# Scratch work ahead of the maximum and value matmuls in each slot of an attention and FFN kernel

**Profile.** How to read it: one execution, slowest core, us unless ns; L and a number is a source line. 1 busy time by engine, 2 the same in 40 slices (tenths; PEclk the granted TensorE clock), 3 DMA queues, 4 the chain that set the end, 5 groups by cost and what they waited for, 6 DMA issues and landing times.

```text
span 568.4 us, 9719 instructions
## 1 busy us (share of the span) xinstructions
PE 545.3 (96%) x3690; PEld 488.1 (86%) x3690; DVE 385.2 (68%) x778; ACT 323.1 (57%) x623; POOL 282.6 (50%) x171
## 2 busy tenths in 40 slices
PE   3899899999999999999999999999999999999995
PEld 2557789898999989899899989999899988989894
DVE  6996787677766777776667677666566777675322
ACT  4657466566575646657554755756455664636341
POOL 4697936739175472927457390845638192000000
PEclk9989999999999999999999999999999999999998
DMA  8021220000001000100001010110001000010000
GB/s 206 21 58 33 58 42 2 20 18 20 20 8 32 19 20 20 38 20 1 19 20 38 20 20 19 24 29 6 20 19 39 20 20 20 6 33 1 20 1 18
DMA packets 11150, 15.25 MB, mean 27 GB/s; under 512 B 1408, under 2 KB 8352, under 8 KB 11104
## 3 DMA queue, kind: packets, MB, share of 16 engines
q1 hardware_dynamic: 11104, 14.63, 11.3%
HBM read 5.05 MB, written 1.05 MB: 11 GB/s over the span
## 4 chain that ended last, share of the span: by engine, by line
PE 91%; DVE 6%; ACT 1%; issue 1%; DMA 1%; POOL 0%; DVEq 0%; POOLq 0%
PE pv_ps L768 37%; PE score_ps L754 10%; PE score_ps L755 10%; PE max_ps L709 10%; PE scratch_ps L682 8%; PE scratch_ps L885 2%; PE scratch_ps L688 2%; PE scratch_ps L896 2%; PE scratch_ps L690 2%; PE scratch_ps L789 2%; PE scratch_ps L689 2%; PE scratch_ps L791 1%; PE scratch_ps L790 1%; PE max_ps L717 1%; DVE neg_max L975 1%
## 5 line engine op out<-in xcount | busy, mean ns | idle before, releaser
L768 PEld LDWEIGHTS pv_ps<-v_one,probs 128*128 128x128 f32 x2048 | 267.6, 191 | 22.3 <-issue 1.3
L768 PE MATMUL pv_ps<-v_one,probs 128*128 128x65 f32 x2048 | 256.2, 268 | 0.0
L975 DVE TENSOR_REDUCE neg_max<-max_ps 128x1 f32<-128x512 f32 x256 | 173.1, 686 | 71.9 <-PE max_ps L709 66.3
L546 ACT ACTIVATE probs<-score_ps 128x512 f32<-128x512 f32 x256 | 152.3, 595 | 120.8 <-PE score_ps L755 117.0
L754 PE MATMUL score_ps<-q_split,k_hi 128*128 128x512 f32 x256 | 121.0, 472 | 0.0
L755 PE MATMUL score_ps<-q_hi,k_lo 65*128 65x512 f32 x256 | 101.2, 395 | 0.0
L709 PE MATMUL max_ps<-k_hi,q_split 128*128 128x512 f32 x237 | 93.8, 400 | 1.7 <-DVE neg_max L975 1.7
L453 POOL TENSOR_TENSOR rotated<-raw 128x1280 f32<-128x1280 f32 x12 | 27.9, 2322 | 109.0 <-ACT v_one L512 109.0
L968 DVE TENSOR_TENSOR q_split<-scratch_ps,q_hi 64x512 fp32r<-64x512 f32 x62 | 42.8, 690 | 19.5 <-ACT q_hi L526 18.9
L709 PEld LDWEIGHTS max_ps<-k_hi,q_split 128*128 128x128 f32 x237 | 44.7, 190 | 12.7 <-DVE neg_max L975 2.7
L461 POOL TENSOR_TENSOR rms_rs<-sum_eps,minus_half 128x20 f32<-128x20 f32 x15 | 53.1, 3543 | 1.2
(11 more groups left out here) (117 smaller groups left out, 652.5 us busy)
## 6 DMA issues: line engine op xcount, KB each, us to landing
q_split<-q_hi SPq DMA_DIRECT2D x32, 256.0 KB, 3.0
out_tok<-x SPq DMA_DIRECT2D x5, 256.0 KB, 3.4
out<-out_tok SPq DMA_DIRECT2D x4, 256.0 KB, 3.5
xn_t<-w_proj SPq DMA_DIRECT2D x1, 576.0 KB, 7.4
h<-x SPq DMA_DIRECT2D x2, 256.0 KB, 4.2
o_tok<-wo SPq DMA_DIRECT2D x1, 512.0 KB, 3.3
q_hi<-max_row SPq DMA_DIRECT2D x31, 4.0 KB
o_tok<-qweights SPq DMA_DIRECT2D x1, 384.0 KB, 5.7
```

The lines of the kernel that those rows point to most:

```text
L546: nc.scalar.activation(probs[s // NT % 2][:, s % NT, :], score_ps[s % 2][:], ACT.Exp).then_inc(exp_done, 1)
L768: last = nc.tensor.matmul(pv_ps[hd % 2][:, c * 65:(c + 1) * 65], probs[hd % 2][:, kc, c * P:(c + 1) * P], v_one[slot][:, kc, :], start=(kc ...
L975: nc.vector.tensor_reduce(neg_max[slot][:, s:s + 1], max_ps[s % 2][:], AX.X, ALU.max, negate=True).then_inc(max_done, 1)
```

**Old kernel.**

| what | value |
|---|---|
| median of 3 runs | 570.1 us |
| profiled execution, time / span | 570.16 / 568.4 us |
| granted TensorE clock, mean | 0.994 |
| TensorE busy | 545.3 us (96%) |
| VectorE / ScalarE / GpSimd busy | 385.2 (68%) / 323.1 (57%) / 282.6 us (50%) |
| chain that ended last | TensorE 91%, VectorE 6% |

**Reference program.**

```python
x = L0_attn_inputs                       # (4, 512, 128)
xn = _layernorm(x, axis=-1)
x = x + _L0_attn_ref(xn, Wq, Wk, Wv, Wo, q_norm_w, k_norm_w) + _L0_ffn_ref(xn, qweights, scales, ...)

# attention
q, k, v = (inputs @ Wq.T), (inputs @ Wk.T), (inputs @ Wv.T)      # 16, 4 and 4 heads of 64
q, k = _rms_norm(q, q_norm_w), _rms_norm(k, k_norm_w)
...                                      # rotary embedding on all tokens but the first
scores = jnp.einsum('bhqd,bhkd->bhqk', q, k)
attn = jax.nn.softmax(scores, axis=-1)
out = jnp.einsum('bhqk,bhkd->bhqd', attn, v)
return out.transpose(0, 2, 1, 3).reshape(b, l, H * DH) @ Wo.T

# feed-forward, three blocks on h = xn
y = _qlora_linear(h, qweights[i0], ...)
y = jax.nn.gelu(_layernorm(y, ln_gamma[blk], ln_beta[blk]), approximate=False)
h = _qlora_linear(y, qweights[i1], ...) + h
```

**Modification.** In the loop over the groups after the first, TensorE's list has the slot's scratch work directly after the score tile instead of at the end of the slot. The lists of the other engines are the same as before, and so are the first group, the table of scratch work and the banks.

```diff
@@ -903,6 +903,8 @@
                 n = b * GROUPS + g
                 for s in range(SLOTS):
                     score_tile(n, g, s)
+                    for what, arg, u in uses_at(b, g, s):
+                        scratch_work(b, g, what, arg, u)
                     for m, tile in max_tiles(b, g, s):
                         max_tile(m, tile)
                     hd = s // NT - 1
@@ -910,8 +912,6 @@
                         pv_tile(n * HG + hd, g, hd, s % NT)
                     else:
                         pv_tile(n * HG - 1, (g + 3) % GROUPS, HG - 1, s % NT)
-                    for what, arg, u in uses_at(b, g, s):
-                        scratch_work(b, g, what, arg, u)
 
             batches(body)
```

**Outcome.** Change in run time: +0.66%.

| | before | after |
|---|---|---|
| median | 570.36 us (12 runs) | 574.17 us (12 runs) |
| ratio after / before | | 1.0066, 95% interval 1.0039 to 1.0094 |
| profiled execution, time / span | 570.16 / 568.4 us | 573.66 / 571.9 us |
| granted TensorE clock, mean | 0.994 | 0.994 |

The kernel became slower by 3.8 us (0.7%). It had been forecast slower, but at 571.2 us, with 573.0 as the upper bound. The two profiled executions have the same mean clock and differ by 3.5 us; in the loop of slots, from 60 us on, the granted clock is 1.00 in both. Runs of one kernel differ by some us with the mean granted clock, in the experiments too, and while the medians take every run, the ratios leave the slow ones out, so single slots and runs at one clock are compared as well.

What follows compares the result with a forecast made beforehand. The prediction took TensorE to bound the changed part. Seams adding 1.4 to 2 us, against about 0.5 us of a maxima wait covered, were netted to plus 1.1 us: 571.2 us, range 569.6 to 573.0.

Steps and rivals of the forecast that it cites:

- TensorE bounds the part: Part the change touches: after 100 us TensorE waits for another engine three times, only 0.4 us of it in the slot loop.
- no new wait of more than some tenths: Loop of slots: starting each piece of scratch work about 1.1 us earlier adds no TensorE wait above some tenths of a us.
- all pieces shift alike: Scratch work in the slots: each piece starts about 1.1 us earlier, so distances between pieces, and reuse of two banks, stay.
- Work of ScalarE and VectorE: What these engines do with the scratch pieces is off the path before and after the change; no cost given.
- The seams as a price: Between TensorE instructions: 0.02 to 0.04 us more per small transpose (some 28), 0.01 per four-transpose slot (some 85); 1.4 to 2 us.
- the short load of the maxima (8 columns): Small load followed short value matmuls; now it hides needlessly under a long score matmul, costing 0.02 to 0.04 us each.
- The waits for maxima: Second group: a maximum tile waited 1.25 us for VectorE; the projection now ahead of it covers about 0.5 us.
- Net: Whole kernel: seam costs against the covered wait give plus 1.1 us, about 571.2 us.
- The other side named beforehand: Whole kernel: free seams and both early maxima waits covered save 1.2 us or a little more, about 568.8; chance of faster 0.15.

**Why the prediction was right in direction and too low in size.**

A slot is one step of the attention loop on TensorE: a score tile, a maximum tile, a block of eight value matmuls (float32, 65 columns) and one piece of scratch work, which may be a transposition. A seam is the time from the start of the last value load to the start of the next weight load.

- Main cause. TensorE is busy without a break in the changed loop, and the new order loses one cheap seam per slot with a transposition. The weight load of a transposition starts 58 ns after the last value load; that of a score, a projection, a feed-forward or an output matmul starts 112 ns after it. With scratch work ahead of the value matmuls a score follows them in every slot, and of 115 cheap seams 1 was left. It cost 4.35 us in 86 slots with four transposes and 1.48 us in 28 with the small one, 5.8 us together; 2.2 us came back from waits, and 3.8 us by the medians are left. With the transpositions put back to the end the slots of the loop took what they took before (490.6 against 490.7 us, both kernels 570.07 us); with them alone moved forward the slots took 495.3 us. With a transposition behind the maximum matmul but ahead of the value matmuls its slot paid in full, and with the maximum matmul behind the transposition, which kept the cheap seam, it paid nothing.
- That TensorE bounds the part, and that no new wait of more than some tenths comes up: right. The kernel after has no wait of TensorE in the changed loop.
- That all pieces shift alike, so that the reuse of the two scratch banks holds: right; no wait for a scratch bank came up. Work of ScalarE and VectorE stayed off the path.
- The seams as a price: the step that failed. A seam was put at 0.01 us for each of some 85 slots with four transposes and 0.02 to 0.04 for each of some 28 small ones, 1.4 to 2 us. They cost 0.051 and 0.053, 5.83 us together. That there would be a price at the seams was right, but the reason given was wrong too: the short load of the maxima (8 columns) was held to be what had saved time behind the value matmuls. Loads of 8 and of 128 columns save the same, 54 ns, as long as they belong to a transposition. The rows that could have told it were there: the load after value matmuls at 0.06 us for one kind and 0.11 for the other.
- The size of the load gave no saving behind short matmuls: the next load starts 112 ns after the load of 8 columns, and 109 ns after the last full one of four. The Trainium skill, page "TensorE: Matmul & The Clock Gate", section "LDWEIGHTS (loading the stationary operand)", lets the load time grow with the columns alone. By that rule a full load takes about 107 ns and one of 8 columns about 7, both estimates. The trace agrees for full loads (112 ns from one value load to the next) and not for the small one, so there the measurement decides.
- The waits for maxima: mis-sized the other way. 0.5 us was forecast to be covered of 1.25. The slot in the second group fell by 1.51 us (3.98 to 2.47), and another one, in a late group without projections, by 0.68 (2.27 to 1.59), where the profile of the kernel before showed 0.4 us idle: a wait in the rows begins only at the end of the record of the matmul in front, and so is less than what the slot loses. In the second group the transposition of slot 3 came earlier, and VectorE began the remainders (L968) that it makes from it at 80.36 and not 81.63 us, first before, then after:

```profile
81.63 1.39 DVE L968 TENSOR_TENSOR q_split<-scratch_ps,q_hi 64x512 fp32r<-64x512 f32 x2 [0.57 <-ACT q_hi L526]
```

```profile
80.36 1.39 DVE L968 TENSOR_TENSOR q_split<-scratch_ps,q_hi 64x512 fp32r<-64x512 f32 x2 [0.38 <-ACT q_hi L526]
```

So VectorE was back at the maxima before TensorE needed them. With the transpositions alone moved forward, 1.09 of the 1.51 us came back. The forecast had seen only the projection that now stands ahead of the wait, not what feeds VectorE earlier.

- Net: 5.8 lost less 2.2 regained, with 0.1 in the other slots, is 3.7 in the slots and 3.8 by the medians; forecast was 1.1. The two mis-sized terms partly cancel: with the wait as small as forecast, the kernel would have lost more than 5 us, an estimate from the two. The direction came out right because the seams cost more than the waits gave, but neither size was foreseen.
- The other side named beforehand, 568.8 us if seams cost nothing and the waits are covered, had its second half come true in full, and its first not at all.

**What to carry to other kernels.**

When one engine is busy all the time and nothing waits, a reordering is priced at its seams, and a seam must be read for each pair of neighbours: take the time from load to load for every pair in the trace before, list which pairs the new order makes and which it drops, and multiply. A saving of 54 ns shows in no line of the page and was 1% of this kernel at 115 seams. Where scratch transposes have to be moved in a kernel like this one, keep them directly behind the short float32 matmuls, if the trace shows the cheap seam there.

**What the runs showed of the hardware.**

Behind the last value matmul (float32, 65 columns) the weight load of a transposition starts 58 ns after the value load (115 times from 60 us on); those of the float32 feed-forward matmuls, and those of the matmuls on rounded operands (scores, projections, output), start 112 ns after it. That holds for 8 and for 128 columns in a transposition's load. Behind long matmuls (512 columns, 0.23 us from one to the next) the difference vanishes: in the kernel after, the load behind that of the second score matmul starts 237 ns after it for a transposition and 235 for other work. Other short matmuls in front of a transposition did not occur. Why a transposition's load may start earlier was not tried, and stays open.
